# A memset and a wait behind each indirect transfer of GpSimd, and other waits between its scatters

### What does this kernel compute?

```python
x = L0_attn_x                                   # (8, 1024, 128) float32
x = x + _layernorm(_L0_attn_ref(_layernorm(x), W_qkv, b_qkv, ...))
x = x + _layernorm(_L0_ffn_ref(_layernorm(x), ln_scale, ln_bias, gate_w, Wg, Wu, Wd, sWg, sWu, sWd))

# attention: 16 heads of 8, phi(x) = elu(x) + 1
kv = jnp.einsum('bshd,bshm->bhmd', pk, v)
z = 1.0 / (jnp.einsum('bshd,bhd->bsh', pq, pk.sum(axis=1)) + 1e-06)
attn = jnp.einsum('bshd,bhmd,bsh->bshm', pq, kv, z)

# experts: silu(x @ wg) * (x @ wu) @ wd, 128 -> 256 -> 128
xn = layernorm(xf) * ln_scale + ln_bias
probs = softmax(xn @ gate_w.T)
tk_probs, tk_idx = top_k(probs, 2)              # weights w, scaled to sum 1
out = _swiglu(xf, sWg, sWu, sWd)                # shared expert
for e in range(8):
    out = out + w[:, e:e+1] * _swiglu(xf, Wg[e], Wu[e], Wd[e])
```

### What was edited?

`rest` sets a tile of 128 x 128 bytes that nothing else reads, and waits for the memset's semaphore; it is called behind each indirect transfer. In `scatter`, the first five batches lose the wait for all four lanes at every fourth transfer. All batches now have what the last three had: a wait for all four lanes at the first transfer of a batch, and from the third on a wait for the landing of the transfer two in front.

```diff
+REST = 128
+        idle = sb("idle", [P, REST], mybir.dt.uint8)
+        rested = sem("rested")

+            rests = [0]
+
+            def rest():
+
+                g.memset(idle[:, :], 0).then_inc(rested, 1)
+                rests[0] += 1
+                pool.wait_ge(rested, rests[0])
+
             def scatter(k, par):
                 pool.wait_ge(slots_ready, k + 1)
                 for i in range(2 * NT):
                     t, c = divmod(i, 2)
                     at = k * 2 * NT + i
-                    if (i % LANES if k < FIRST else i) == 0 and at:
+                    if i == 0 and at:
                         for lane in lane_out:
                             pool.wait_ge(lane, 16 * (at // LANES))
-                    if k >= FIRST and i >= WINDOW:
+                    if i >= WINDOW:
                         pool.wait_ge(lane_out[(at - WINDOW) % LANES], 16 * ((at - WINDOW) // LANES + 1))
                     g.indirect_dma_start(slots_dram, ...).then_inc(lane_out[i % LANES], 16)
+                    rest()

             def scatter_y(n):
...
                     g.indirect_dma_start(routed_dram, ...).then_inc(y_out[h % YB][t], 16)
+                    rest()
```

### What does the profiler show before the change?

One profiled execution on the slowest core, in us unless ns is written; L12 is line 12 of the kernel. 1 busy time (PEld: TensorE's weight loads), 2 busy tenths in 40 slices (PEclk: granted clock), 3 DMA queues, 4 the chain that ended last, 5 costly groups with the idle time before them and its releaser, 6 DMA issues.

```text
span 493.7 us, 9251 instructions
## 1 busy us (share of the span) xinstructions
PE 428.9 (87%) x2565; PEld 350.2 (71%) x2574; DVE 328.3 (66%) x1411; ACT 274.8 (56%) x629; POOL 269.6 (55%) x326
## 2 busy tenths in 40 slices
PE   4985999999999999869989999956999998899820
PEld 4665676776767685749759989954999997789410
DVE  6798898989898989917463254811232228885877
ACT  4562675767767676535635646522545554466762
POOL 4000045655556545657656777667777777767600
PEclk9997999999999999979999999995999999999985
DMA  7882001111111111166516556536755659967353
GB/s 222 262 341 87 1 27 48 49 42 39 41 50 44 42 38 48 66 199 202 166 44 199 180 182 186 169 126 175 250 194 191 206 180 402 316 208 261 123 212 127
DMA packets 41556, 73.37 MB, mean 149 GB/s; under 512 B 8771, under 2 KB 23622, under 8 KB 40486
## 3 DMA queue, kind: packets, MB, share of 16 engines
q1 hardware_dynamic: 32870, 54.07, 34.2%
q0 software_dynamic: 8640, 18.76, 10.5%
HBM read 45.41 MB, written 27.39 MB: 147 GB/s over the span
## 4 chain that ended last, share of the span: by engine, by line
PE 52%; DVE 25%; DMA 10%; SPq 5%; issue 4%; ACT 2%; POOL 1%; DVEq 0%; ACTq 0%
PE bank_p L888 11%; PE bank_g L888 11%; PE bank_h L898 11%; PE bank_g L742 5%; PE bank_h L742 3%; PE bank_t L877 3%; DVE st_r L1200 3%; DVE keep L1314 2%; PE bank_t L788 2%; DMA keep<-in_L_attn_x 2%; DVE hid_s L1291 2%; DMA slots_dram<-keep 2%; DMA u_rows<-routed_dram 2%; PE bank_t L781 2%; SPq L434 2%
## 5 line engine op out<-in xcount | busy, mean ns | idle before, releaser
L628 POOL DMA_INDIRECT slots_dram<-u_rows,slot_i x128 | 123.3, 963 | 144.3 <-DMA slots_dram<-u_rows,slot_i 66.4
L888 PE MATMUL bank_p<-xbT,wgu_slots 128*128 128x256 f32 x284 | 74.9, 387 | 3.6 <-DVE hid_s L1280 3.6
L888 PE MATMUL bank_g<-xbT,wgu_slots 128*128 128x256 f32 x284 | 75.4, 390 | 1.8 <-issue 1.8
L898 PEld LDWEIGHTS bank_h<-wdn,hid_s 128*128 128x128 f32 x568 | 74.0, 192 | 4.2 <-issue 0.8
L898 PE MATMUL bank_h<-wdn,hid_s 128*128 x568 | 74.6, 276 | 0.5 <-issue 0.5
L888 PEld LDWEIGHTS bank_p<-xbT,wgu_slots 128*128 128x128 f32 x284 | 55.0, 194 | 12.4 <-DVE hid_s L1280 4.8
L1280 DVE TENSOR_TENSOR hid_s<-act_s,bank_p 128x512 f32<-128x512 f32 x36 | 24.7, 686 | 54.9 <-PE bank_p L888 38.1
L888 PEld LDWEIGHTS bank_g<-xbT,wgu_slots 128*128 128x128 f32 x284 | 49.9, 196 | 6.2 <-issue 2.2
L1280 DVE TENSOR_TENSOR hid_s<-q_e,bank_p 128x512 f32<-128x512 f32 x35 | 23.9, 683 | 41.7 <-PE bank_p L888 39.6
L638 POOL DMA_INDIRECT routed_dram<-pk,yi x40 | 41.0, 1026 | 13.8 <-issue 8.5
L638 POOL DMA_INDIRECT routed_dram<-pqT,yi x38 | 37.3, 981 | 11.6 <-issue 9.8
(11 more groups left out here) (313 smaller groups left out, 905.7 us busy)
## 6 DMA issues: line engine op xcount, KB each, us to landing
wgu_slots<-wgu_dram SPq DMA_DIRECT2D x71, 256.0 KB
xn<-slots_dram SPq DMA_DIRECT2D x36, 144.0 KB
v<-slots_dram SPq DMA_DIRECT2D x35, 144.0 KB, 2.7
keep<-in_L_attn_x SPq DMA_DIRECT2D x8, 512.0 KB, 4.0
pair_rows<-routed_dram SPq DMA_DIRECT2D x4, 1024.0 KB, 6.0
out_dram<-keep SPq DMA_DIRECT2D x7, 512.0 KB, 2.6
wgu_dram<-keep SPq DMA_DIRECT2D x2, 1024.0 KB, 5.3
slots_dram<-u_rows,slot_i POOLq DMA_INDIRECT x128, 2.3
```

Of the source, the lines that this page charges most:

```text
L628: g.indirect_dma_start(slots_dram, bass.IndirectOffsetOnAxis(ap=slot_i[par][:, c * NT + t:c * NT + t + 1], axis=0), u_row[par][:, t, :], N ...
L888: last = mm(bank[i % 2][:, c * W:(c + 1) * W], w_unit(i)[:, which * INTER + c * P:which * INTER + (c + 1) * P], xbT[:, i % XDEEP, :], star ...
L898: last = mm(bank[:, t * E:(t + 1) * E], hid[:, i % XDEEP, c * W + t * P:c * W + (t + 1) * P], wdn[:, ds(e, 1), c * E:(c + 1) * E].rearrang ...
```

### What were the times without the change?

| What | Value |
|---|---|
| median of 3 runs | 496.53 us |
| profiled execution | 495.45 us |
| its span | 493.7 us |
| mean granted TensorE clock | 0.96 |
| TensorE matmul busy | 428.9 us (87%) |
| VectorE busy | 328.3 us (66%) |
| ScalarE busy | 274.8 us (56%) |
| GpSimd busy | 269.6 us (55%), 326 instructions |
| GpSimd, scatter to slots_dram | x128, 963 ns in the mean |
| idle ahead of these, ended by an earlier one's landing | 66.4 us, 52 times |

### Did it help?

Run time went up by 6.2%.

The kernel with the change takes 526.03 us in the median (523.62 to 530.21, 10 runs), beside 495.03 us for the kernel before in the same runs (492.83 to 499.34, 10 runs). The ratio is 1.0618, with a 95% interval of 1.0579 to 1.0656: slower by 6.2%. The profiled execution has a span of 523.5 us (before: 493.7), and the mean granted clock is 0.938 (before: 0.96).

What follows compares the result with a forecast made beforehand. GpSimd was taken to bound the kernel from 266 us on: 36 us of rests, less about 6 idle, put its last transfer near 496 us; 22 more gave a 518 us span, some 3 more 521 us, between 503 and 538.

Steps and rivals of the forecast that it cites:

- GpSimd had hardly any margin where the change acts: From 266 us on, GpSimd needs 2.52 us for a unit's two routed_dram transfers, TensorE about 2.84 us for the unit.
- an expected 0.27 us per rest, partly hidden: Memset and wait behind every indirect transfer: 0.27 us each, partly hidden behind the idle 0.30 us.
- 134 result transfers: The routed_dram transfers from 266 us on, where rests don't hide: 134 x 0.27 = 36 us.
- some 6 us of GpSimd's spare time: GpSimd's idle time from 266 us on, about 6 us, leaving its last transfer some 30 us later.
- the rests behind the slots_dram transfers hide in the waits for landings: Behind the slots_dram transfers, memset and wait are hidden by the waits for landing; no time was added for them.
- the last transfer leaves near 496 us and 22 us follow: End of the kernel: GpSimd's last transfer near 496 us, then 28 us less about 6 of slack, a span of 518 us.
- One term, the rest: Rests behind the routed_dram transfers from 266 us on: 134 x 0.27 = 36 us.
- the two wrong ones above: GpSimd's idle time of about 6 us from 266 us on, and rests behind slots_dram transfers hiding in landing waits.
- the main term: Rests behind 134 routed_dram transfers from 266 us on, 0.27 us each: 36 us.
- the waits for landings bring at most 1 us: First batches: transfers at 1.5 to 1.6 us each, GpSimd from 27.4 to about 25 us a batch, at most 1 us gained.
- The strongest other way: The memset runs inside GpSimd's 0.30 us gap and costs nothing, and earlier scatters give 495 us; no separate chance given.

### Why was the prediction right, and where its terms were off?

The main cause: a memset of 0.22 us behind every result transfer, on a GpSimd that issues them without rest and ends last ahead of the final load. A smaller one: a second wait in front of each slots_dram transfer, beside that for a landing, in the last three batches. With memset and wait behind the 142 result transfers (to routed_dram) alone, the kernel took 518.35 us beside 497.12, 4.1% of the measured 6.2%. With them behind the slots_dram transfers and the landing waits, but not behind the result transfers, it took 505.29 us beside 497.07, the other 1.9%. The two add up to 6.0%.

- That GpSimd had hardly any margin where the change acts, although it was busy for only 55% of the span. Right. Its issues stood 1.26 us apart, two of them for a unit in which TensorE had 2.84 us; two at 1.46 us are 2.93 us, more than a unit. In the chain that ended last GpSimd's share rose from 1% to 23%. TensorE's work stayed the same (430.1 us busy beside 428.9), and its waits grew from 6.1 to 19.3 us ahead of unit 32 and by a new one of 11.5 us, ahead of weights that SyncE issued only behind a pair load. So the lower mean clock (0.938 beside 0.96) is not where the time went.
- That an expected 0.27 us per rest, partly hidden, falls on 134 result transfers. Right in kind, too large: the distance went from 1.26 to 1.46 us, 0.20. The memset takes 0.22 us, and the wait for it adds nothing, since the gap of 0.28 us behind the memset stands in the place of the 0.30 us that stood behind the transfer. With a memset of one column (0.12 us) the distance was 1.35 us and the kernel took 514.2 us. 134 x 0.20 = 27 us, not 36. The Trainium skill, Perfetto Trace Analysis, DMA Instruction — SWDGE (GPSIMD), says that such an instruction's recorded end is that of making descriptors and not that of moving the data; the trace agrees, with 0.96 us of recorded issue and 2.3 us in the median until the landing.
- That some 6 us of GpSimd's spare time would be taken off. Wrong: the last 46 distances between result transfers (units 48 to 70) took 64.2 us before, 6 over 46 x 1.26, and 75.2 us after, 8 over 46 x 1.46. The 6 us were not spare: most of them are issues that take longer than 0.96 us because, as it seems, they start while VectorE adds; beyond 0.96 us each these issues took 4 us in all before and 8 after. The mean issue of a result transfer was 0.99 us before and 1.02 after, 142 x 0.034 = 5 us in all.
- That the rests behind the slots_dram transfers hide in the waits for landings. Wrong: the sixteen transfers of batch 7 went from 24.2 to 28.2 us, and those of batch 8 from 23.8 to 25.3, where the forecast had nothing. With the result transfers freed of rests batch 7 still took 28.7 us, and with a memset of one column too. The memset does hide, but a transfer now starts 0.77 us behind the landing that it waits for, instead of 0.27, and this doesn't hang on the memset's width.
- That the last transfer leaves near 496 us and 22 us follow. It left at 502.53 us, and 21.0 us followed. One term, the rest, was 9 us too large, and the two wrong ones above were too small by some 16 together. That 521 us was forecast and 526.03 measured, inside 503 to 538, is so in part luck: the direction and the main term were right, and errors in the others took each other away.
- That the waits for landings bring at most 1 us. Right alone: with them and no rests the kernel took 496.8 us beside 497.07, a ratio of 0.9984 (0.9959 to 1.0009), since the first rows of a unit were loaded no sooner (213.65 us beside 212.09). The size of the gain on GpSimd was off: 1.5 to 1.6 us for a transfer were forecast, and most went 1.27 us apart, so the first five batches were out 8.3 us sooner; 1.53 us came only with the rests in. The forecast also didn't ask what they are worth beside the rests. With the old pauses at every fourth transfer of the first five batches and all rests, the kernel took 543.25 us beside 497.07, a ratio of 1.0958, about 17 us over the whole change. Four transfers with three distances of 1.46 us and a pause need 7.46 us, a batch 29.8 us, and VectorE brings one every 26.4.
- The strongest other way, that the memset runs inside the gap of 0.30 us at no cost, fell: it starts where the issue ends, and the gap comes behind it.

### What carries over to other kernels?

Read an engine's load by stage, from the distance between its starts, and not from its busy share: GpSimd at 55% had 0.3 us of margin in the 2.84 us of a unit, and 0.2 us on each of its two transfers used it up. A change that wins nothing alone can be worth much beside another: ask for each part which engine sets the pace with the other part in. A wait that is already met can still cost something when it stands beside one that is not: look at the time from the landing to the start. When a wait names a load, look at when that load was issued and what stood ahead of it in its queue.

### What did the runs show of the hardware that was not expected?

- A wait for an instruction of GpSimd itself, put between two of its result transfers, cost nothing that can be seen: 0.28 us of idle behind the memset, 0.30 us without one. What came on top was the memset, 0.22 us for 128 columns of bytes and 0.12 us for one column, so over half of it is fixed.
- With any rest in front of it, a slots_dram transfer that must also wait for the landing of the one two in front keeps a rhythm of about 3.06 us for two, whatever the memset's width. In the kernel with the one-column memset (timeline of GpSimd, with the memsets left out):

```profile
100.53 0.96 POOL L639 DMA_INDIRECT slots_dram<-u_rows,slot_i  x1 [0.63 <-POOL idle L625]
...
101.94 0.96 POOL L639 DMA_INDIRECT slots_dram<-u_rows,slot_i  x1 [0.32 <-POOL idle L625]
...
103.59 0.96 POOL L639 DMA_INDIRECT slots_dram<-u_rows,slot_i  x1 [0.57 <-POOL idle L625]
...
104.97 0.96 POOL L639 DMA_INDIRECT slots_dram<-u_rows,slot_i  x1 [0.31 <-POOL idle L625]
```

  With the 128-column memset the same stretch has 101.94 and 105.00, also 3.06 us for two, and with the waits for landings and no rests 2.54 us:

```profile
102.69 0.96 POOL L639 DMA_INDIRECT slots_dram<-u_rows,slot_i  x1 [0.68 <-DMA slots_dram<-u_rows,slot_i]
...
105.23 0.95 POOL L639 DMA_INDIRECT slots_dram<-u_rows,slot_i  x1 [0.32 <-DMA slots_dram<-u_rows,slot_i]
```

  The landing itself comes about 2.28 us behind the start of a transfer in all three. What differs is the time from the landing to the start of the transfer that waits for it. By the times at which the landings are signalled it is 0.77 us in 90 of the 109 such transfers of the kernel with the change whose landing the trace tells, never less, and 0.27 us in 91 of 112 in the kernel with no rests. The change's kernel has the wait for the landing as an instruction of its own in GpSimd's queue, 112 times; with no rests there is none:

```profile
L638 POOLq EVENT_SEMAPHORE  x112: 17/17/17, 68.4 to 343.8; - x112
```

  The kernel before has such instructions too, where it waits for all four lanes, and no memset. There the next transfer starts 0.80 us behind the last landing, in all fifteen pauses within the first five batches. So the extra 0.5 us go with the wait that stands by itself and not with the memset, and this is why the narrow memset won nothing in batch 7. A kernel with the second wait and no memset was not run.
- Some issues of GpSimd took up to 2.4 us instead of 0.96. In the kernel with the change eleven result transfers start while one of VectorE's additions of 1024 columns from SBUF is under way, and all eleven are long (1.19 to 2.37 us). Each ends 0.84 to 0.87 us behind the end of the addition, or of the next one where that had begun before. The four beside which an addition only starts later take 0.96 to 0.97 us. GpSimd's timeline and then VectorE's, for two of them:

```profile
439.95 2.03 POOL L650 DMA_INDIRECT routed_dram<-pk,yi  x1 [0.28 <-POOL idle L625]
490.89 2.37 POOL L650 DMA_INDIRECT routed_dram<-pk,yi  x1 [0.28 <-POOL idle L625]
```

```profile
439.90 1.22 DVE L1737 TENSOR_TENSOR pair_rows<-pair_rows 128x1024 f32<-128x1024 f32 x1
490.08 1.21 DVE L1796 TENSOR_TENSOR keep<-keep 128x1024 f32<-128x1024 f32 x1
491.20 1.22 DVE L1737 TENSOR_TENSOR pad_rows<-pad_rows 128x1024 f32<-128x1024 f32 x1
```

  The Trainium skill, SBUF — State Buffer, Who interferes with whom, says that a VectorE instruction with two inputs in SBUF gets in the way of a GpSimd instruction that reads SBUF, and not of one that only writes there. The rows agree in time for an issue that reads its offsets from SBUF. No run here took the additions away, so the times fit this closely and no experiment shows it. One issue of 1.37 us (at 313.03 us) has no such addition beside it.
